# Transposing softmax probabilities in 64-row halves of TensorE's array

**Profiler page.** How to read it: one execution, slowest core, us unless ns; L and a number is a source line. 1 busy time by engine, 2 the same in 40 slices (tenths; PEclk the granted TensorE clock), 3 DMA queues, 4 the chain that set the end, 5 groups by cost and what they waited for, 6 DMA issues and landing times. The chain is left out here.

```text
span 3347.6 us, 61433 instructions
## 1 busy us (share of the span) xinstructions
PE 3276.9 (98%) x21584; PEld 2919.7 (87%) x21584; DVE 2269.5 (68%) x5749; ACT 1503.6 (45%) x4136; POOL 1493.1 (45%) x1133
## 2 busy tenths in 40 slices
PE   6899999999999999999999899999999999999997
PEld 5799999999999999999999778888888888888886
DVE  5688888888888888888888854444444444444443
ACT  4566666666666666666666631111111111111110
POOL 1255555555565555555554443333333333333334
PEclk8999999999999999999999999999999999999999
DMA  3122322323233323223232252111111111111110
GB/s 117 45 74 74 74 74 74 74 71 83 70 74 78 75 70 76 73 72 77 70 81 72 55 155 62 51 51 50 50 50 50 43 34 43 44 47 43 47 51 26
DMA packets 521789, 217.49 MB, mean 65 GB/s; under 512 B 385472, under 2 KB 465344, under 8 KB 521536
## 3 DMA queue, kind: packets, MB, share of 16 engines
q1 hardware_dynamic: 521536, 214.24, 24.4%
HBM read 148.14 MB, written 66.06 MB: 64 GB/s over the span
## 5 line engine op out<-in xcount | busy, mean ns | idle before, releaser
L796 PE MATMUL proj_ps<-matrices 128*128 128x256 f32 (+1 forms) x2560 | 805.2, 315 | 4.5 <-DVE matrices L1088 3.0
L798 PE MATMUL proj_ps<-matrices 128*128 128x256 f32 (+1 forms) x2560 | 780.5, 305 | 0.0
L797 PE MATMUL proj_ps<-matrices 128*128 128x256 f32 (+1 forms) x2560 | 779.8, 305 | 0.0
L1523 ACT ACTIVATE hid<-hid_ps,b_c 128x512 f32<-128x512 f32 x256 | 176.6, 690 | 1155.5 <-PE hid_ps L1466 1155.5
L1559 DVE CAST hid_hi<-hid 128x512 fp32r<-128x512 f32 x256 | 156.7, 612 | 711.4 <-ACT hid L1523 711.4
L796 PEld LDWEIGHTS proj_ps<-matrices 128*128 128x128 f32 x2560 | 488.5, 191 | 38.3 <-issue 5.8
L798 PEld LDWEIGHTS proj_ps<-matrices 128*128 128x128 f32 x2560 | 488.4, 191 | 22.1
L990 ACT ACTIVATE probs<-quad_ps,neg_max 128x256 f32<-128x256 f32 x1024 | 468.8, 484 | 77.9 <-DVE neg_max L1114 68.8
L797 PEld LDWEIGHTS proj_ps<-matrices 128*128 128x128 f32 x2560 | 489.2, 191 | 16.3
L1114 DVE CUSTOM_DVE_ANT_0 quad_ps<-quad_ps,mask 128x256 f32<-128x256 f32 x1024 | 402.2, 458 | 13.0 <-POOL mask L708 8.7
L1464 PE MATMUL hid_ps<-z_t_hi,matrices 128*128 128x512 f32 x1024 | 399.1, 390 | 5.0 <-PEq L394 4.4
(11 more groups left out here) (114 smaller groups left out, 6702.8 us busy)
## 6 DMA issues: line engine op xcount, KB each, us to landing
pe<-x SPq DMA_DIRECT2D x32, 512.0 KB, 3.7
pe_rows<-pe SPq DMA_DIRECT2D x32, 512.0 KB, 2.8
pe_again<-pe_rows SPq DMA_DIRECT2D x32, 512.0 KB, 3.7
node_rows<-rows SPq DMA_DIRECT2D x64, 256.0 KB, 2.9
z_blocks<-node_rows SPq DMA_DIRECT2D x64, 256.0 KB, 4.3
z<-node_rows SPq DMA_DIRECT2D x16, 1024.0 KB, 6.8
xr<-x SPq DMA_DIRECT2D x16, 1024.0 KB, 8.0
out<-xr SPq DMA_DIRECT2D x64, 256.0 KB, 2.0
```

The lines of the kernel that those rows point to most:

```text
L796: mm(out, stat_hi, mov_hi, start=first, stop=False)
L797: mm(out, stat_hi, mov_lo, start=False, stop=False)
L798: return mm(out, stat_lo, mov_hi, start=False, stop=last)
```

**Starting point.**

- median of three runs: 3350.12 us (3349.99 to 3352.5)
- profiled execution: 3349.4 us
- its span: 3347.6 us
- TensorE matmul busy: 3276.9 us (98%)
- TensorE weight load busy: 2919.7 us (87%)
- VectorE busy: 2269.5 us (68%)
- ScalarE busy: 1503.6 us (45%)
- GpSimd busy: 1493.1 us (45%)
- mean granted TensorE clock: 0.992

**Computes.**

```python
def _attn(q, k, v, mask):
    Bq, Nt, _ = q.shape
    Ns = k.shape[1]
    qh = q.reshape(Bq, Nt, H, HD).transpose(0, 2, 1, 3)
    kh = k.reshape(Bq, Ns, H, HD).transpose(0, 2, 1, 3)
    vh = v.reshape(Bq, Ns, H, HD).transpose(0, 2, 1, 3)
    scores = jnp.einsum('bhid,bhjd->bhij', qh, kh) * SCALE
    scores = jnp.where(mask[:, None] > 0, scores, -jnp.inf)
    w = jax.nn.softmax(scores, axis=-1)
    out = jnp.einsum('bhij,bhjd->bhid', w, vh)
    return out.transpose(0, 2, 1, 3).reshape(Bq, Nt, D)
...
h = jnp.maximum(_layernorm(x, axis=-1), 0.0)
x = x + _L0_gnn_ref(h, adj, ...)
```

**Patch.** The transposes of a group are issued per pair of heads, in four rounds of eight. In each instruction 64 rows of `probs` (one half of the array) are the stationary operand, and the 64x64 identity of the same rows the moving one. Neighbouring instructions use the two halves of the array, for two different heads and so two PSUM banks. The first round takes rows 0 to 63 of the one head and 64 to 127 of the other, for both pairs; the second the remaining rows, and waits on a new semaphore until the pair's first round is through. A first round waits for the exponentials of both heads of its pair; the semaphore for the splits rises by two at the end of a pair's second round.

```diff
--- before.py
+++ after.py
@@ -488,7 +488,7 @@
         s_scores = sem("scores_done")
         s_max = sem("max_ready")
         s_exp = sem("exp_ready")
-        s_probs_t = sem("probs_transposed")
+        s_first_rows, s_probs_t = sem("probs_first_rows_transposed"), sem("probs_transposed")
         s_pt_hi = sem("probs_t_hi_ready")
         s_pt_lo = sem("probs_t_lo_ready")
         s_pv, s_rows, s_inv, s_biased = late.s_pv, late.s_rows, late.s_inv, late.s_biased
@@ -866,13 +866,27 @@
                                       start=q is q_hi and k is k_hi, stop=q is q_lo)
                 last.then_inc(s_scores, 1)
 
-            def transpose_probs(h, u):
-                pe_eng.wait_ge(s_exp, h.head0 + u + 1)
-                for j in range(NT):
-                    for t in range(NT):
-                        last = tr(quad_ps[u % QUAD][:, j * N + t * P:j * N + (t + 1) * P],
-                                  probs[:, u % QUAD, t, j * P:(j + 1) * P], ident[:, :])
-                last.then_inc(s_probs_t, 1)
+            def transpose_probs(h, q):
+
+
+
+                for own in range(2):
+                    for p in (2 * q, 2 * q + 1):
+                        if own:
+                            pe_eng.wait_ge(s_first_rows, h.pos * PAIRS + p + 1)
+                        else:
+                            pe_eng.wait_ge(s_exp, h.head0 + 2 * p + 2)
+                        for j in range(NT):
+                            for t in range(NT):
+                                for a in range(2):
+                                    u, half_rows = (2 * p + (a ^ own)) % QUAD, slice(a * HD, (a + 1) * HD)
+                                    first = j * N + t * P + a * HD
+                                    last = tr(quad_ps[u][:, first:first + HD],
+                                              probs[half_rows, u, t, j * P:(j + 1) * P], ident[half_rows, half_rows])
+                        if own:
+                            last.then_inc(s_probs_t, 2)
+                        else:
+                            last.then_inc(s_first_rows, 1)
 
             def weigh_values(h, p):
                 if p == 0:
@@ -944,8 +958,7 @@
                         for j, c in TURNS:
                             side_piece(h.side, j, c)
                     side_pieces(h, q, 0)
-                    for u in range(q * QUAD, (q + 1) * QUAD):
-                        transpose_probs(h, u)
+                    transpose_probs(h, q)
                     if q or h.before is not None:
                         late.transpose_heads(pe_eng, h if q else h.before, (2 * q - 2) % PAIRS)
                         late.transpose_heads(pe_eng, h if q else h.before, (2 * q - 1) % PAIRS)
```

**Predicted.** TensorE was taken to bound the attention part. Of 0.78 us less a group, 0.3 for switching, 0.1 for second rows and 0.2 for waiting left about 0.18 us, 22 us in all: 3328 us, range 3280 to 3390.

**After the run.** The kernel needs nearly the same time, 0.18% less.

| | before | after |
|---|---|---|
| median of 20 runs each | 3350.74 us (3348.85 to 3352.5) | 3344.89 us (3339.55 to 3349.88) |
| ratio, 95% interval | | 0.9982 (0.9976 to 0.9988) |
| span of the profiled execution | 3347.6 us | 3341.2 us |
| TensorE matmul busy | 3276.9 us | 3237.8 us |
| mean granted TensorE clock | 0.992 | 0.989 |

The change is faster by 0.18%, 5.9 us. In the profiled executions TensorE's busy time falls by 39 us, and the span by 6.

The account below looks back on a forecast made before the run.

Parts of the forecast that it names:

- A pair in about half the time: Transposes on TensorE: two half-array transposes run side by side in about 60 ns, against 109 ns for a whole one.
- the rival: Transposes: loads of 128 columns keep a pair at 109 ns, adding 45 us, ending near 3395 us; chance of slower 0.33.
- Switching: Around each group's transposes: going from the whole array to halves and leaving again costs 0.3 us a group.
- the wait between rounds: Within a group's transposes: the second rows wait for the first to land, costing about 0.1 us.
- The wait for the exponentials: Before the second pair's transposes: all four heads' exponentials are needed earlier, costing 0.2 us a group on average.
- the gross gain: A group's transposes take 0.96 us in place of 1.74: 0.78 us less, before the costs are taken off.

**Why the direction was right and the size wrong.**

**What sets the time.** The prediction forecast 3328 us, 22 us less than before, and 5.9 us less were measured. The main cause of the small gain is a wait. The half transposes themselves take a third off their block, from 1.744 to 1.167 us, but the order that came with them, in rounds over all four heads, makes TensorE wait for the last exponentials. With the exponentials taken over half of their columns (the other half of the probabilities is left out), so that they are ready in time in most groups, the changed kernel took 3307.8 us in place of 3344.89, 37.1 us less, and the kernel before with the same exponentials 3348.52 in place of 3350.83. The order alone, with whole transposes, took the kernel before from 3350.47 to 3386.52 us, 36.1 us. So without most of the wait the change gains 40.7 us (3348.52 to 3307.8), and with it 5.9 (3350.74 to 3344.89, ratio 0.9982, 0.9976 to 0.9988). That 40.7 less 36.1 comes so near to 5.9 is in part luck: the wait costs the four blocks of a batch 0.90 us with whole transposes and 1.33 with halves, and 0.34 of it is left with the short exponentials.

**A pair in about half the time: right.** The prediction put 60 ns on two half transposes side by side, about half of the 109 ns of a whole one, because two half-array matmuls of the scores go side by side at the pace of one whole. The starts in the trace are 2 to 10 ns apart within a pair and 62 ns from pair to pair. So the rival, that weight loads of 128 columns would hold a pair at 109 ns, is refuted. The Trainium skill says in "TensorEngine Tiling (Array Packing)", Key Properties, that different tiles can load weights and multiply in parallel; the 62 ns agree.

**Switching right, the wait between rounds too high.** Forecast were 0.3 us a group for going from the whole array to its halves and back, and 0.1 for the second rows, which wait until the first have landed. Measured in a group without other waits: 0.086 us at the entry, 0.05 in the second step, 0.025 at one pair in the second rounds (83 ns in place of 59), 0.09 at the exit (some 0.155 us from the last pair's start in place of 0.062) and 0.055 in the whole transposes that follow, 0.31 us in all. The wait for the first rows to land shows no step of its own beyond the 0.025: the round of the other two heads stands between. The same section of the Trainium skill says that a change of the tiling mode drains TensorE; these steps agree, and the page gives no price.

**The wait for the exponentials: the step that failed.** The prediction saw that the second two heads of a group need all four heads' exponentials before three quarters of the work is done, and that in the group it looked at "the gain is lost to waiting". It then put 0.2 us on the average group, from rows of one group. There are four kinds: the first and the second group of each of the two attentions. Measured over 1.167 us, the block loses 0 and 0.17 us in the second attention and 0.92 and 0.25 in the first by the means, 0.33 us on average. The worst kind, first groups of the first attention, is the one it had rows of: there the last exponential ends 0.88 us after the transposes begin (7.00 against 6.12 us after the scores), and with TensorE ready for the second two heads after some 0.3 us it loses all that it gained and more. Of 0.75 us gross (1.744 less sixteen times 0.062), 0.31 and 0.33 leave 0.11 us a group, where 0.18 was forecast. Over 128 groups the wait cost some 17 us more than its term. The term for the second rows, put at 0.1 us where almost nothing shows, gave some 12 us back, and that offset is luck; the gross gain, 0.75 us in place of 0.78, took another 4.

**What was not in the sum.** The worst kind varies from 1.85 to 2.75 us, because DMA loads now often land later than VectorE wants them: blocks of the first attention's stored result (edge rows), which the next projections need. What VectorE waited for between 120 and 1880 us, the largest of its waits for block loads, in the kernel after (engine, tile and line, who released it: us in total, times, longest):

```profile
DVE turned L1164 <- DMA blocks<-edge_rows: 8.7, 14, 1.3
```

In the kernel before the same view has only this line for it:

```profile
DVE turned L1151 <- DMA blocks<-pe_rows: 0.5, 2, 0.3
```

VectorE turns those blocks before it takes the next maxima, so a late load delays the exponentials. All 13 groups of this kind over 1.86 us, among groups 8 to 119, have such a wait before them, and none of the other 15 has. With short exponentials this part stayed: 10.5 us of such waits, and a mean of 1.51 us in that kind over its median of 1.20. No run took the late loads away, and why they land late stays open.

The sum also took all 128 groups to gain alike, and put nothing on the ends of the attention part. Of the 17 us that the forecast missed by, some 9 come from the gain per group (0.11 us in place of 0.18) and some 7 from the ends. In the profiled executions the kernel after gains 11.9 us from group 8 to group 120. But it is 4.4 us behind when group 8 begins, 1.0 of it before the first transposes, where the change has not acted yet (they begin between 71.1 and 75.7 us in the seven kernels' profiled executions). It loses 2.3 us from group 120 to the last, and behind the last group it gains 1.2 back. The wait for exponentials is longer there too: 10.3 us in place of 6.2 before group 8, and 14.9 in place of 8.3 from group 120 on. Busy time and granted clock of two stretches near the start, in the kernel before:

```profile
72.00:102.00 30.00, 27.14 (x221) 24.55 (x219) 22.14 (x67) 20.47 (x62) 2.07 (x2) 1.00 0.03 9
102.00:132.00 30.00, 23.97 (x181) 21.38 (x180) 17.41 (x51) 13.81 (x38) 12.37 (x9) 0.94 0.19 58
```

And after (columns: length in us, busy us of TensorE's matmuls and weight loads, VectorE, ScalarE and GpSimd with their counts, granted clock, DMA share, GB/s):

```profile
72.00:102.00 30.00, 26.09 (x269) 23.49 (x268) 20.17 (x63) 20.42 (x64) 1.92 (x1) 0.96 0.04 10
102.00:132.00 30.00, 23.04 (x182) 21.39 (x181) 18.35 (x52) 14.10 (x39) 12.50 (x9) 0.81 0.06 22
```

TensorE is busy for a microsecond less in each, and the granted clock, 2.4 GHz for most of the kernel and 1.2 GHz in parts of these stretches, has a mean of 0.81 in place of 0.94 in the second. This goes with the order: in that stretch the clock was 0.70 to 0.81 in all four kernels that transpose in rounds, with whole transposes too (0.80), and 0.94 in the three that go head by head, in one profiled execution each. How much of the 4.4 us the clock took and how much the waits stays open.

**What to carry to other kernels.**

When work on the bounding engine is made shorter, write down for each kind of iteration when its inputs are ready and when the shorter block first needs the last of them. An order that consumes its producers one by one hides lateness that an order in rounds exposes, and here that cost some 35 us of a gain of 41. Look at every kind of iteration before averaging one. To show that a wait is the cause, shorten the producer and keep the consumer's place, with the same edit on the old kernel as control: moving the consumer moved what hangs on it, and made the kernel slower.

**What the runs showed of the hardware.**

Two 64-row float32 transposes with 128 stationary and 64 moving columns ran every 62 ns side by side, where one whole 128x128 transpose takes 109 ns in a stream, so the weight loads of both halves, 128 columns each, keep a pace of 62 ns. One visit to the half-array mode cost some 0.3 us in all against the pure pace of the pairs, and 0.055 us of it fell on the four whole transposes behind it (0.411 us in place of 0.356), which one wouldn't look for in the row of the changed line.
